# A pair-weighted averaging kernel: TensorE's row stage without a loop, other leads for x and v, and another order of the layernorm work on GpSimd

### What is the reference?

```python
x = _gn(x)                                   # group norm, 32 groups of 2 channels, per position
zn = layer_norm(z, gamma_z, beta_z)          # z: (1, 384, 384, 128)
logits = einsum('bqkz,zh->bhqk', zn, w_z) + b_z + INF * (mask - 1)
w = softmax(logits, axis=-1)                 # weights for all rows
mn = layer_norm(x, gamma_m, beta_m)          # x: (1, 512, 384, 64)
v = (mn @ w_v + b_v).reshape(B, S, N, 8, 32)
o = einsum('bhqk,bskhc->bsqhc', w, v)        # the average, the largest part
g = sigmoid(mn @ w_g + b_g)
out = x + (o * g).reshape(B, S, N, 256) @ w_o + b_o
```

### What does the change do?

TensorE's rows are written out as straight code, all 512; ScalarE and VectorE keep their loops. x is turned 6 rows ahead and no longer 10, v is formed 3 (or 2) rows ahead and no longer 9 (or 8); the waits between the engines follow, that of the average on v now standing in every even step. VectorE's sums over a group are cut into two halves in successive steps. GpSimd shifts and scales the next group between centring and normalising the present one. The steps of the layernorm operations move: in a group's period of 8 steps the sums for the variance were taken in step 7 and the fp16 part stored in step 3 of the next period; now the second half of the variance is in step 6 and the store in step 0, ahead of the sigmoid of the gate.

```diff
-LEAD_X = 10
+LEAD_X = 6
+V_ODD = 3
+V_EVEN = 2
...
             loop_start[0] = 1
-            with pool.Fori(1, NG // 2) as it:
+            with pool.Fori(1, NG // 2 - 1) as it:
                 for e in range(2):
-                    shift(it, e)
-                    scale_x(it, e)
                     centre(it, e)
-                    residual(it - 1, e)
+                    residual(it - 1 + e, 1 - e)
+                    shift(it + e, 1 - e)
+                    scale_x(it + e, 1 - e)
                     normalise(it, e)
...
                 def v_hi(q, i):
                     wait(act, v_pe, it, 24, 3 * q + i + 1)
-                    if i == 0 and q % 4 == 0:
-                        wait(act, o_pe, it, PERIOD, 2 * q - R)
+                    if i == 0:
+                        wait(act, o_pe, it, PERIOD, 2 * q - 2 * R + 2)
...
-                m = ln_group(it, c, {1: -5, 2: 1}, 17)
+                m = ln_group(it, c, {1: -2, 2: 6}, 11)
                 if m:
                     wait(act, ln_centred, it, 2, m + 1)
                     square(m)
-                m = ln_group(it, c, {1: -3, 2: 5}, 13)
+                m = ln_group(it, c, {1: 1, 2: 9}, 8)
                 if m:
                     wait(act, ln_normed, it, 2, m + 1)
                     wait(act, x_pe, it, R, 4 * (m - 1))
                     store_hi(m)
                 gate_of(0)
...
+            HALF = R * T // 2
+
+            def mean_of(m, half):
+                rows = slice(half * HALF, half * HALF + HALF)
+                dve.tensor_reduce(ln_sum[:, rows], xa[:, m % 2, rows, :], axis=AX_X, op=ALU.add).then_inc(ln_summed, 1)
+
+            def variance_of(half):
+                rows = slice(half * HALF, half * HALF + HALF)
+                dve.tensor_reduce(ln_ssq[:, rows], sq[:, rows, :], axis=AX_X, op=ALU.add).then_inc(ln_ssummed, 1)
...
-                m = ln_group(it, c, {1: -7, 2: -1}, 19)
+                m = ln_group(it, c, {1: None, 2: 3}, 14)
                 if m:
                     wait(dve, ln_scaled, it, 2, m + 1)
-                    mean_of(m)
-                    wait(dve, ln_summed, it, 2, m + 1)
+                    mean_of(m, 0)
+                m = ln_group(it, c, {1: None, 2: 4}, 13)
+                if m:
+                    mean_of(m, 1)
+                    wait(dve, ln_summed, it, 4, 2 * m + 2)
                     mean_out()
-                m = ln_group(it, c, {1: -5, 2: 1}, 17)
+                m = ln_group(it, c, {1: -2, 2: 6}, 11)
                 if m:
                     wait(dve, ln_squared, it, 2, m + 1)
-                    variance_of(m)
-                    wait(dve, ln_ssummed, it, 2, m + 1)
+                    variance_of(0)
+                m = ln_group(it, c, {1: -1, 2: 7}, 10)
+                if m:
+                    variance_of(1)
+                    wait(dve, ln_ssummed, it, 4, 2 * m + 2)
                     variance_out()
...
                     if a == 0:
                         wait(pe, glo_sb, it, PERIOD, c - 1)
-                        if c % R == 0:
-                            wait(pe, vh_sb, it, 24, 12 * (c // R + 1))
-                            wait(pe, vl_sb, it, 24, 12 * (c // R + 1))
+                        if c % 2 == 0:
+                            wait(pe, vh_sb, it, 24, 3 * (c // 2) + 3)
+                            wait(pe, vl_sb, it, 24, 3 * (c // 2) + 3)
...
             pe.wait_ge(xs_const, 4)
-            steps(pe, step, prefetch=True)
+            for c in range(-LEAD_X, S + AFTER):
+                step(0, c)
```

More of the change, by code:

```diff
@@ L261, in passes, with steps @@
                 body(QT_LOOPS - 1, False, True)
-        def steps(eng, step, prefetch=False):
+        def steps(eng, step):
             for c in range(-LEAD_X, FIRST):
                 step(0, c)
-            with nc.Fori(0, LOOPS, engines=[eng.engine], hint_back_edge=prefetch) as it:
+            with eng.Fori(0, LOOPS) as it:
                 for c in range(FIRST, FIRST + PERIOD):
@@ L502, in _ @@
             shift(0, 1)
+            scale_x(0, 1)
             normalise(0, 0)
-            scale_x(0, 1)
             centre(0, 1)
             normalise(0, 1)
+            residual(0, 0)
+            shift(1, 0)
+            scale_x(1, 0)
             loop_start[0] = 1
-            with pool.Fori(1, NG // 2) as it:
+            with pool.Fori(1, NG // 2 - 1) as it:
                 for e in range(2):
-                    shift(it, e)
-                    scale_x(it, e)
                     centre(it, e)
-                    residual(it - 1, e)
+                    residual(it - 1 + e, 1 - e)
+                    shift(it + e, 1 - e)
+                    scale_x(it + e, 1 - e)
                     normalise(it, e)
             loop_start[0] = 0
-            residual(NG // 2 - 1, 0)
-            residual(NG // 2 - 1, 1)
+            last = NG // 2 - 1
+            centre(last, 0)
+            residual(last - 1, 1)
+            shift(last, 1)
+            scale_x(last, 1)
+            normalise(last, 0)
+            centre(last, 1)
+            residual(last, 0)
+            normalise(last, 1)
+            residual(last, 1)
         @block.scalar
@@ L636, in step @@
                 if c % 2:
[L637 to L640, removed]
+                    if exists(it, c, V_ODD):
+                        v_hi((c + V_ODD) // 2, 0)
+                elif exists(it, c, V_EVEN):
+                    v_hi((c + V_EVEN) // 2, 2)
                 gate_of(1)
-                if c % 2 and exists(it, c, 9):
-                    v_hi((c + 9) // 2, 1)
+                if c % 2 and exists(it, c, V_ODD):
+                    v_hi((c + V_ODD) // 2, 1)
                 if exists(it, c, 0):
@@ L842, in _ @@
             dve.wait_ge(ln_scaled, 1)
-            mean_of(0)
-            dve.wait_ge(ln_summed, 1)
+            mean_of(0, 0)
+            mean_of(0, 1)
+            dve.wait_ge(ln_summed, 2)
             mean_out()
@@ L855, in _ @@
             variance_of(0)
-            dve.wait_ge(ln_ssummed, 1)
+            variance_of(1)
+            dve.wait_ge(ln_ssummed, 2)
             variance_out()
@@ L860, in _ @@
             normalised(T - 1, 1)
-            for w in range(2 * T * (T - 1), 2 * T * T):
+            for n, w in enumerate(range(2 * T * (T - 1), 2 * T * T)):
                 weights_lo(w)
+                if n == 1:
+                    dve.wait_ge(ln_scaled, 2)
+                    mean_of(1, 0)
+                if n == 3:
+                    mean_of(1, 1)
+                    dve.wait_ge(ln_summed, 4)
+                    mean_out()
             def step(it, c):
@@ L874, in step @@
                 if c % 2:
[L875 to L878, removed]
+                    if exists(it, c, V_ODD):
+                        v_lo((c + V_ODD) // 2, 0)
+                elif exists(it, c, V_EVEN):
+                    v_lo((c + V_EVEN) // 2, 2)
                 if exists(it, c, 0):
@@ L883, in step @@
                                              ALU.mult, ALU.mult).then_inc(gated_sb, 1)
-                m = ln_group(it, c, {1: -7, 2: -1}, 19)
+                m = ln_group(it, c, {1: None, 2: 3}, 14)
                 if m:
                     wait(dve, ln_scaled, it, 2, m + 1)
-                    mean_of(m)
-                    wait(dve, ln_summed, it, 2, m + 1)
+                    mean_of(m, 0)
[3 more added lines that the diff above has]
+                    wait(dve, ln_summed, it, 4, 2 * m + 2)
                     mean_out()
-                m = ln_group(it, c, {1: -5, 2: 1}, 17)
+                m = ln_group(it, c, {1: -2, 2: 6}, 11)
                 if m:
                     wait(dve, ln_squared, it, 2, m + 1)
-                    variance_of(m)
-                    wait(dve, ln_ssummed, it, 2, m + 1)
+                    variance_of(0)
+                m = ln_group(it, c, {1: -1, 2: 7}, 10)
+                if m:
+                    variance_of(1)
+                    wait(dve, ln_ssummed, it, 4, 2 * m + 2)
                     variance_out()
-                if c % 2 and exists(it, c, 9):
-                    v_lo((c + 9) // 2, 1)
+                if c % 2 and exists(it, c, V_ODD):
+                    v_lo((c + V_ODD) // 2, 1)
                 if exists(it, c, 0):
@@ L1024, in project @@
                 def project(q, i):
-                    if i == 0:
-                        wait(pe, xt_sb, it, R, q + 1)
+                    if i < 2:
+                        known = not isinstance(it, int) or R * it + q + i < S // 2
+                        wait(pe, xt_sb, it, R, q + i + known)
                     if i != 1:
@@ L1041, in turn_x @@
                         wait(pe, xlo_done, it, 2, m + 1)
-                    wait(pe, vl_sb, it, 24, 3 * q - 1)
+                    if q == 1:
+                        pe.wait_ge(xt_sb, 1)
+                    wait(pe, vl_sb, it, 24, 3 * (q - 1) - 1)
                     for u in range(2 * T):
@@ L1066, in step @@
                 if c % 2:
[L1067 to L1070, removed]
```

(8 more changed lines are left out.)

### Where does the old version spend its time?

One profiled execution on the slowest core, in us unless ns is written; L12 is line 12 of the kernel. 1 busy time (PEld: TensorE's weight loads), 2 busy tenths in 40 slices (PEclk: granted clock), 3 DMA queues, 4 the chain that ended last, 5 costly groups with the idle time before them and its releaser, 6 DMA issues.

```text
span 3117.9 us, 159680 instructions
## 1 busy us (share of the span) xinstructions
PE 2912.0 (93%) x70202; PEld 2101.6 (67%) x70202; DVE 2216.5 (71%) x3405; ACT 1951.8 (63%) x3192; POOL 1733.1 (56%) x624
## 2 busy tenths in 40 slices
PE   6787659999999999999999999999999999999999
PEld 4555436777777777777777777777777777777776
DVE  7999956666666666766676667676766676766665
ACT  4666555666666666666666666666666666666664
POOL 4767665555555555555555555555555555555530
PEclk9988869999999999999999999999999999999999
DMA  8988611222211112222121222221112222121111
GB/s 349 383 340 326 250 42 44 65 64 64 64 54 56 58 58 64 64 64 63 54 62 51 59 64 64 64 61 57 54 54 64 64 64 64 56 62 54 54 44 44
DMA packets 213606, 287.38 MB, mean 92 GB/s; under 512 B 5366, under 2 KB 202104, under 8 KB 202248
## 3 DMA queue, kind: packets, MB, share of 16 engines
q1 hardware_dynamic: 211776, 276.84, 26.1%
q0 software_dynamic: 192, 0.59, 0.1%
q10 hardware_dynamic: 1032, 0.21, 0.0%
HBM read 227.29 MB, written 50.33 MB: 89 GB/s over the span
## 4 chain that ended last, share of the span: by engine, by line
PE 78%; DVE 11%; issue 6%; ACT 2%; POOL 2%; ACTq 0%; DVEq 0%; DMA 0%; POOLq 0%
PE pair L1004 47%; PE pair L1034 11%; PE pair L1020 10%; DVE reg_o L795 4%; PE pair L1056 3%; PE pair L1058 2%; PE pair L1057 2%; PE pair L1044 2%; DVE reg_a L812 2%; DVE pair L882 1%; DVE reg_g L900 1%; DVE reg_v L871 1%; ACT reg_a L652 1%; ACT reg_v L623 1%; DVE reg_g L760 1%
## 5 line engine op out<-in xcount | busy, mean ns | idle before, releaser
L1004 PE MATMUL pair<-wth,reg_v 128*32 128x384 f16 x24576 | 1685.3, 327 | 25.5 <-ACT reg_v L623 17.9
L1004 PE MATMUL pair<-reg_w,reg_v 128*32 128x384 f16 x12288 | 1046.5, 327 | 0.0
L615 ACT ACTIVATE reg_g<-pair,wback 128x384 f32<-128x384 f32 x1024 | 594.3, 580 | 715.4 <-PE pair L1020 714.4
L871 DVE TENSOR_TENSOR reg_v<-pair,reg_v 128x512 f16<-128x512 f32 x768 | 529.4, 690 | 547.9 <-ACT reg_v L623 547.4
L1004 PEld LDWEIGHTS pair<-wth,reg_v 128*32 128x32 f16 x24576 | 679.7, 97 | 332.3 <-ACT reg_v L623 32.6
L900 DVE TENSOR_TENSOR reg_g<-pair,reg_g 128x768 f16<-128x768 f32 x512 | 488.7, 955 | 235.3 <-ACT reg_g L647 234.1
L882 DVE SCALAR_TENSOR_TENSOR pair<-pair,reg_g 128x768 f32<-128x768 f32 x512 | 493.1, 963 | 68.1 <-PE pair L1004 63.7
L647 ACT ACTIVATE reg_g<-pair 128x768 f16<-128x768 f32 x512 | 415.6, 812 | 174.4 <-DVE pair L882 141.0
L623 ACT ACTIVATE reg_v<-pair 128x512 f16<-128x512 f32 x768 | 454.8, 592 | 84.7 <-PE pair L1004 51.7
L491 POOL TENSOR_TENSOR reg_x<-reg_x 128x1512 f16<-128x1512 f32 x64 | 197.3, 3083 | 547.7 <-ACT reg_x L592 547.7
L486 POOL TENSOR_TENSOR ln_rstd<-ln_var,mhalf 128x24 f32<-128x24 f32 x64 | 268.6, 4197 | 320.1 <-DVE ln_var L838 320.1
(11 more groups left out here) (136 smaller groups left out, 4112.2 us busy)
## 6 DMA issues: line engine op xcount, KB each, us to landing
reg_v<-in_x SPq DMA_DIRECT2D x12, 4096.0 KB, 13.0
reg_x<-in_x SPq DMA_DIRECT2D x64, 768.0 KB, 4.8
reg_o<-in_x SPq DMA_DIRECT2D x64, 768.0 KB, 5.0
out<-reg_o SPq DMA_DIRECT2D x64, 768.0 KB, 4.8
reg_x<-in_L_conv_z SPq DMA_DIRECT2D x36, 1024.0 KB, 11.8
reg_z<-in_L_conv_z SPq DMA_DIRECT2D x36, 1024.0 KB, 12.3
mk<-in_L_conv_mask POOLq DMA_DIRECT2D x3, 192.0 KB, 2.8
reg_w<-in_L_conv_w_v ACTq DMA_DIRECT2D x1, 64.0 KB
```

What stands on the lines that cost most here:

```text
L615: act.activation(gate[:, s % 2, a, :], ps_g[:, 0:N], ACT.Sigmoid, scale=wback[:, 1:2]).then_inc(g_sb, 1)
L871: dve.tensor_tensor(vl[at].rearrange("p u n -> p (u n)"), ps_vx[i % 2][:, :], vh[at].rearrange("p u n -> p (u n)"), op=ALU.subtract).then_ ...
L1004: last = mm(ps_o[c % 2][32 * j:32 * j + 32, a, :], v[:, b, T * s + k, h * HC:(h + 1) * HC], w[:, k, h, :], start=k == 0 and n == 0, stop=k ...
```

### How long did it take before?

| | |
|---|---|
| time, median of 3 | 3115.78 us (3115.39 to 3116.51) |
| the profiled execution's own time, and its span | 3119.7 us, 3117.9 us |
| PE busy | 2912.0 us, 93% of the span |
| DVE, ACT, POOL busy | 2216.5, 1951.8, 1733.1 us |
| PE busy from 800 to 1600 us | 782.84 of 800 us, granted clock 1.00 |
| one turning of x to the next (two rows), chain of waits | 1023.10 to 1033.16 us |
| an average's half and a gate's half after it, chain of waits | 1.46 and 0.33 us; an unheld part of v 0.44 us |
| DVE gates an average (L882) | 0.96 us each; in an even step it begins at 1053.67 us, the step's end is at 1055.35 us |
| DVE sums a group of 8 rows (L829, L832) | 1.74 us each |
| instructions fetched (queue 8) | 9.55 MB |

### What was expected?

TensorE was taken to bound the row stage, busy 782.84 of 800 us. From 3115.8 us, 79 us of gains and 79 us of stall cancel; with GpSimd's latency perhaps partly hidden, 3112 us was likeliest, range 3080 to 3150.

### Faster or slower?

Change in run time: -0.48%.

| | before | after |
|---|---|---|
| time, median | 3116.51 us (3115.39 to 3117.17) | 3101.05 us (3100.63 to 3102.35) |
| ratio, 95% interval | | 0.9952 (0.9938 to 0.9967) |
| span of the profiled execution | 3117.9 us | 3100.0 us |
| PE busy | 2912.0 us | 2883.2 us |
| instructions fetched (queue 8) | 9.55 MB | 8.96 MB |

The account below looks back on a forecast made before the run.

Parts of the forecast that it names:

- The new stall: At the gate: TensorE wants the sigmoid's bank before ScalarE is done, 1.3 us in each of some 61 groups, 79 us lost.
- The 4 us: In the total: GpSimd's latency may be partly hidden, so the likeliest case was put at 3112 us, against 3115.8 before.
- The rival: At the gate: the stall also delays v's parts behind the store, 2 us a group, about 3158 us; slower overall had 0.36.
- The loop's back edge: In TensorE's 16-row loop: waits once a turn, at its first average and inside v behind it; straight code loses 44 us.
- The small waits: In the row stage: VectorE's sums cut into halves lose some 11 us of small waits.
- The start: At the start: new order avoids 9 us of VectorE waiting for an unscaled group; a shorter lead-in gives perhaps 15 us.

### Why the forecast of a nearly even balance held, where its terms were off, and what was luck

The forecast was 3112 us, from 79 us of gains and 79 us of a new stall; the time was 3101.05 us against 3116.51. What made the kernel faster by 15 us on balance is a large gain from straight code and shorter leads, of which a new stall of TensorE took most back. With straight code and the leads alone (x 6 and v 3 rows ahead, the layernorm steps moved along, the fp16 store still four steps behind the variance) the kernel took 3030.34 us, a ratio of 0.9734 to the kernel before; the whole change, with its store two steps behind the variance, gives only 0.9952. The stall is shown by one run: with the store of a group one step later and nothing else changed the kernel took 3037.64 us, a ratio of 0.9733, and from 600 to 3000 us the stall was gone from the trace.

**The new stall (forecast 1.3 us in 61 groups, 79 us): right in mechanism, a little too small.** The trace lists 1.26 us each, 57 times from 600 to 3000 us, and the rows in which it stands are longer by 1.40 and 1.48 us, so some 88 us in 61 groups. The steps of the reckoning are in the trace: the variance was forecast 6.0 us into its step and came 6.0 us into it; GpSimd needs 4.17 + 2.76 us, the store 1.47 us, and the sigmoid stands behind it on an engine that works in order. The Trainium skill says so too (PSUM — Partial Sum Buffer, section Engine vs sequencer instructions: the queues of ScalarE, VectorE and GpSimd are strict FIFO); this trace agrees, with ScalarE idle for 1.62 us, during the last 1.2 us of which the gate's product lay ready. The missing 0.1 to 0.2 us a stall is what the view of waits doesn't count: PE's listed idle time is shorter than the lengthening of the row. The 4 us by which the forecast lay under an even balance were put down to a stall partly hidden. It wasn't hidden. The rival, a stall of 2 us a group, didn't come either.

**The loop's back edge (forecast 44 us): right cause, too small.** That waits listed under ScalarE's and VectorE's handling of v belong to the edge, because they come once in 16 rows and not once in 8, was shown by straight code alone: they vanished, and the kernel took 3080.03 us (ratio 0.9873). The count alone would not have proved it: the small waits for L900 and L652 also came 28 times, once in 16 rows, and they stayed without the loop. By lengths of rows the edge cost 1.94 us each of the 28 times that the loop went back, 54 us, and the row behind the loop was 3.9 us longer, 58 us in all. Straight code alone gains only 40 us, since the edge had hidden a small wait of another cause in every second group.

**The small waits (forecast 11 us, by halved sums): not by the halves, and too small.** These are the 6.6 and 4.3 us listed for VectorE's L900 and ScalarE's L652. They cost 0.74 us in 16 rows, some 23 us with those outside the loop. The leads with the layernorm steps moved along removed them with the sums whole, so the halves weren't needed. Halves alone made a stall of their own, as they moved the mean one step on (3171.93 us, 59 us slower), and leave open what they do for the small waits. In the kernel before, ScalarE waits at the first v of a group for the average of the row to end before it overwrites v, and VectorE is late behind it, ahead of its whole sum:

```profile
1037.35 0.60 ACT L623 ACTIVATE reg_v<-pair 128x512 f16<-128x512 f32 x1 [0.81 <-PE pair L1004]
1037.98 0.69 DVE L871 TENSOR_TENSOR reg_v<-pair,reg_v 128x512 f16<-128x512 f32 x1 [2.47 <-ACT reg_v L623]
1039.45 1.74 DVE L832 TENSOR_REDUCE ln_ssq<-reg_a 128x24 f32<-128x1536 f32 x1
```

With v 3 rows ahead that wait no longer binds. That it alone was the cause is read from the trace and not shown, as the step of the sum moved as well.

**The start (forecast 9 + 15 us): held.** Row 32 begins 29.5 us earlier, and 4.6 us of that is work on v and x that now falls to the last rows: 24.9 us. Row 0 alone is 22.1 us earlier; kernels with the old leads differ among themselves by up to 3.4 us there (445.8 to 449.2 us), so the start is known no better than that. The leads without the rest bring row 32 forward by 15.3 us; the other 14 us come with the rest of the change. The run with the leads alone had two halts, in which VectorE waited for GpSimd's scaling of a group, 7.56 us in the first; in the kernel after one such wait of 1.8 us is left. That GpSimd's new order alone does it wasn't tried. The forecast put the 9 us down to the halt alone. The kernel before has one of 7.53 us, and rows 6 and 7 are 9.2 us longer by it, but TensorE is listed as idle for only 6.6 us of that. Its granted clock fell during this idle time and was 0.50 from 488.8 to 495.6 us, so its first matmuls after the halt ran at half speed, and there the rest was lost.

**Sum.** 58 + 23 + 25 - 88 = 18 us, against 17.9 between the two profiled spans and 15.5 between the medians. The gains were 106 us and not 79, the stall 88 and not 79. Both sides were sized too small from the same kind of reading, listed idle time or lateness where the length of the rows counts, and the two errors partly cancel. The sum of 79 and 79 hit by the mechanism; that the time came within 11 us of the forecast is in part luck.

The chance of faster by over 0.2% was put at 0.42 and that of slower at 0.36, because the two sides of the sum were equal. The lengths of the rows in the trace before, taken in place of the listed waits, would have put the gains at about 100 us and the balance clearly on the faster side.

### What carries over to other kernels?

When an operation with a long chain behind it is moved in an engine's fixed order, add up the chain from its first input to the step in which the result is taken, and look at what stands behind that step: here 10.1 us between the two steps were 1.6 us too few, and one step more gave 63 us back (3101.05 to 3037.64 us). Read the cost of a wait from the distance between repeated operations and not only from the listed idle time, and compare how often a wait comes with the periods of the code: a wait that comes once in a turn of the loop may belong to the loop, whatever releaser is named, and a version in straight code tells. The count alone doesn't: two small waits here came once a turn, too, and were not the loop's. Test the parts of a joint change one by one, as two parts of this one are worth 82 us and all of them 15.

### What did the runs show of the hardware?

TensorE waits for its own instructions at the edge of a loop even with a hint ahead of it: 1.94 us a turn in the kernel before, 1.34 us with the shorter leads. In both, a fetch of 16384 bytes on queue 8 (the instructions' queue) begins 0.2 to 0.3 us after TensorE takes up work behind the edge, in 27 and 26 of 28 turns. The Trainium skill (Runtime: NRT & Kernel Launch, section Instruction fetch mechanics) says that a taken branch breaks the sequential prefetch; the trace agrees, by the 1.94 us a turn that went with the loop.

Straight code isn't free of it. With the store one step later, 26 waits named issue stood from 600 to 3000 us, up to 1.2 us long, each with a fetch of queue 8 that had begun 2.2 to 2.7 us before work went on, and all in rows in which loads of x and stores of the result are moving. With straight code and the shorter leads alone, where the transfers come in three shorter bursts, there was no such wait. Between one run's 81.39 us and the other's 80.5 us for 16 rows it is worth 24 us. That the long burst delays the fetch is read from the two traces; no run changed the transfers alone. Busy transfers by themselves don't do it: in the run without these waits, too, 78 fetches began behind 2 us in which the 16 DMA engines were at least 0.8 busy. Such traffic over 4 us stood ahead of 54 fetches in the run with the waits, 15 of them waited for, and ahead of none in the other run. So it stays open whether the long burst or the place of the fetches in it decides.

TensorE is busy nearly all the time in this stage, and yet one halt took its clock down. In the kernel before it stood idle for 6.6 us, from 484.0 to 490.6 us, and its granted clock, 1.00 until then, was 0.50 (1.2 GHz in place of 2.4) from 488.8 to 495.6 us. The kernel after has no such halt there and keeps 1.00 from 430 us on.
